# Where a recurrent scan scales its drive: one pass ahead of the loop, or a copy on ScalarE at the end of each step

## The chip, the cores and the metric

The kernel runs on one core of one Trainium2 chip. The metric is the device time of one execution in microseconds (us). Engines are called PE (TensorE), PEld (its weight loads), ACT (ScalarE), DVE (VectorE), POOL (GpSimd) and SP (SyncE, which issues the large transfers).

## What is computed

A scan over T = 32 time steps (FitzHugh-Nagumo neurons, a batch of 32 by 256 units) makes a sequence; a transformer layer with attention and a mixture of 8 experts works on that sequence afterwards. The change lies in the scan:

```python
def _derivative(q, p, drive, coupling, bias):
    i_couple = jnp.tanh(q) @ coupling.T
    dq = q - q ** 3 / 3.0 - p + drive + i_couple + bias
    dp = EPSILON * (q + ALPHA - BETA * p)
    return (dq, dp)

def _rk4_step(q, p, drive, coupling, bias):
    dq1, dp1 = _derivative(q, p, drive, coupling, bias)
    dq2, dp2 = _derivative(q + 0.5 * DT * dq1, p + 0.5 * DT * dp1, drive, coupling, bias)
    ...
    q_next = q + DT / 6.0 * (dq1 + 2 * dq2 + 2 * dq3 + dq4)
    q_next = jnp.clip(q_next, -CLAMP, CLAMP)
    return (q_next, p_next)
...
x = x + ffn(scan(cond_2048, cond_2048, x, coupling, bias), ...)
```

The drive of step t is row t of `x`. Each step has four stages in a chain, and each step needs the one before it.

## The kernel before

The state of a step is a tile of 128 partitions by 64 columns (two halves of 32 columns, one for each chunk of units). PE builds the four stage sums in four PSUM banks, `SUM_BANK[0..3]`, out of small matmuls: `couple(k)` multiplies the tanh of the state by the coupling (16 matmuls, L1067), `add` brings in one scaled tile (4 matmuls, L1055), and `close(k)` adds the cubic term `kap` last and signals `rk_mm`. In the records every matmul is there twice, so an `add` is 8 records and a `couple` 32. A fifth sum, `REST_BANK`, makes the slow variable.

Engines meet through counting semaphores: `rk_mm` (a stage sum is closed), `rk_act` and `rk_dve` (so many instructions of the step are done on ACT or DVE). One step runs like this. ACT waits for the closed sum and makes tanh and square (L538); DVE waits for the square and makes the cubic term (L744) and the state (L740); PE waits for tanh, couples, waits for the cubic term and closes the next sum. So a stage is a ring PE, ACT, DVE, PE. At the end of a step DVE makes `r_sb` (L771) and `q_scaled` (L773). ACT waits for `q_scaled`, copies it into the sequence (`trace`, with an address that depends on the step) and squares it (`sq_norm`).

The first stage of the next step is different, since its cubic term `kap1` (L753) comes from `q_scaled` and not from a closed sum. Its sum is put together on PE in this order: the drive row through a 128x128 matmul (L1075), `couple(0)`, `r_sb`, `q_scaled` with the coefficient `lin1`, and `kap1`. Behind it come the two matmuls of `square_sums` (L1038) and the second stage's terms. DVE makes `w_sb` (drive minus `r_sb`, L754) and from it three `lead` tiles (L737).

Ahead of the loop the drive (all 32 rows, one transfer of 1024 KB) is scaled and given its bias in place: half by POOL (L463), half by DVE (L717). PE, DVE and POOL, ACT start when the four transfers counted by `in_rk` have landed, the drive among them, and PE and DVE also wait for the two halves (`drive_ok`). ACT and DVE carry along the splitting of attention weights in each step (L542, L749); of these weights the rows for the first FIRST = 4 steps are loaded apart (`in_first`), the rest behind them (`in_attn`). Each of PE, DVE and ACT runs its own loop of one step for a round; ACT has two loops, 4 steps and 28. After the scan ACT loads the table of the square root (L567).

Of the kernel before, what the change touches and what calls it, by code (L numbers as in the profile page):

```python
# [14 lines left out]
ds = bass.ds  # L15

P = 128
STEPS = 1
# [38 lines left out]
def combine():  # L57
# [20 lines left out]
    "lin1": LAST + LAST / STAGE[0],  # L78
# [75 lines left out]
def build(nc, drive_in, x_tok, cond, coupling_t, coefs, bias, ln_w, ff_ln_w, wqkv, wo, gate_w, w1, w3, w2, table, out):  # L154
    ctx = ExitStack()
    with ctx:
# [36 lines left out]
        drive = sb("drive", [P, T, W])  # L193
# [57 lines left out]
        def rk():  # L251
            return rk_room.take(W)
# [5 lines left out]
        w_sb, r_sb = rk(), rk()  # L258
# [57 lines left out]
        in_rk, in_unit = sem("in_rk"), sem("in_unit")  # L316
        in_const = sem("in_const")
# [51 lines left out]
        DVE0, ACT0 = 2, 4  # L369
# [9 lines left out]
        DVE_AT = numbered("kap1 w lead2 lead3 lead4 kap2 q2 kap3 q3 kap4 q4 r qscaled")  # L379
        ACT_AT = numbered("tanh2 sq2 tanh3 sq3 tanh4 sq4 tanh1 sq1 trace norm")  # L380
# [19 lines left out]
        def _(sp):  # L400
# [4 lines left out]
            sp.dma_start(drive[:, 0:T, :], drive_in).then_inc(in_rk, 16)  # L405
            for signal, lo, hi in ((in_first, 0, FIRST), (in_attn, FIRST, T)):
                for (dst, _, n), src in zip(PIECES, (wqkv, wo)):
                    sp.dma_start(dst[:, lo * n:hi * n], src.rearrange("p a n -> p (a n)")[:, lo * n:hi * n]).then_inc(signal, 16)
            sp.dma_start(const[:, :], table).then_inc(in_const, 16)
# [44 lines left out]
        def _(pool):  # L454
# [4 lines left out]
            pool.wait_ge(in_rk, 16 * N_RK_IN)  # L459
            nc.gpsimd.tensor_scalar(bias_now, bias_sb, BETA, -ALPHA, ALU.mult, ALU.add).then_inc(bias_ok, 1)  # L460
            pool.wait_ge(bias_ok, 1)
            driven = drive[:, 0:T, :].rearrange("p t (c b) -> p c t b", c=DC)
            nc.gpsimd.tensor_scalar(driven[:, 0], driven[:, 0], BETA, bias_now[:, 0:1], ALU.mult, ALU.add).then_inc(drive_ok, 1)  # L463
# [55 lines left out]
        def _(act):  # L519
# [12 lines left out]
            def steps(r):  # L532
                for t in (r * STEPS + k for k in range(STEPS)):
# [10 lines left out]
                    for k in range(1, 4):  # L544
# [3 lines left out]
                        do(sq_sb, made, ACT.Square, scale=STAGE[k - 1])  # L548
                        if k <= len(PIECES):
                            high(k - 1)  # L550
# [7 lines left out]
                    do(sq_norm, q_scaled, ACT.Square, scale=LAST)  # L558

            act.wait_ge(in_first, 16 * N_ATTN)  # L560
            with act.Fori(0, FIRST // STEPS) as r:
                steps(r)
            act.wait_ge(in_attn, 16 * N_ATTN)
            with act.Fori(FIRST // STEPS, T // STEPS) as r:
                steps(r)
# [138 lines left out]
        def _(dve):  # L704
# [325 lines left out]
        def _(pe):  # L1030
# [11 lines left out]
            pe.wait_ge(drive_ok, 2)  # L1042
            pe.wait_ge(scale_ok, len(COEFFICIENTS))
            with pe.Fori(0, T // STEPS) as r:
                for t in (r * STEPS + k for k in range(STEPS)):
# [13 lines left out]
                    def couple(k):  # L1059
# [4 lines left out]
                        for c, to in itertools.product(range(DC), range(DC)):  # L1064
                            for j in range(QN):
# [3 lines left out]
                                   start=False, stop=False, skip_group_check=True)  # L1069
# [5 lines left out]
                    mm(bank[SUM_BANK[0]][:, 0:W], scale_of["w"], drive[:, ds(t, 1), :].rearrange("p a b -> p (a b)"),  # L1075
# [329 lines left out]
```

## Time and profile before

| | us |
|---|---|
| median of 3 runs (lowest, highest) | 657.32 (655.42, 660.61) |
| the profiled execution, its own time | 656.97 |
| its span, first to last instruction | 654.9 |
| scan, from the first stage sum's matmul to the last stage sum's tanh | 11.1 to 168.4 |
| PE busy, DVE busy, ACT busy in the span | 560.5, 300.6, 217.1 |

Times in a row are counted from the start of the span; 2.07 us lie outside of it. A row of the timeline gives start, duration, engine, line, operation, tiles, count, and in brackets how long the engine had been idle and what ended that. `SPq` rows are transfers being issued.

### The profile page before, as it was taken

The numbers are of one execution on the slowest core, as the hardware profiler recorded it, in microseconds if no ns is written. First come the engines' busy times: TensorE is split into PE (matmuls) and PEld (weight loads), VectorE is DVE, ScalarE is ACT, GpSimd is POOL, SyncE is SP. The second block draws the span as 40 slices with busy tenths as digits, with TensorE's granted clock in tenths as the row PEclk, the third lists the DMA queues.
The fourth block names the chain that finished last, engine by engine and source line by source line (L and its number), as shares of the span: only waits on it lengthen the run. The fifth ranks groups of instructions, "written<-read, shape, count | busy, mean of one in ns | idle before, by whom it ended". The sixth has DMA issues, their size and how long they took to land.

```text
span 654.9 us, 30459 instructions
## 1 busy us (share of the span) xinstructions
PE 560.5 (86%) x12643; PEld 455.4 (70%) x12644; DVE 300.6 (46%) x850; ACT 217.1 (33%) x675; POOL 121.7 (19%) x97
## 2 busy tenths in 40 slices
PE   2899999999696698979877833999999999999992
PEld 2788888888586687879777822466666666666662
DVE  2466666666487838758653265112222222122220
ACT  3344444444453544634632220112212112122120
POOL 1000000000053432514400002022322313213211
PEclk9799999999797898989996665899999999999997
DMA  8300000000400000000040062225655612112113
GB/s 302 139 1 0 0 0 0 0 0 0 170 0 3 1 1 2 2 3 0 1 168 1 1 236 93 73 59 157 200 184 172 220 24 32 18 30 32 16 24 81
DMA packets 21304, 40.03 MB, mean 61 GB/s; under 512 B 1936, under 2 KB 15504, under 8 KB 20880
## 3 DMA queue, kind: packets, MB, share of 16 engines
q1 hardware_dynamic: 16816, 33.53, 14.5%
q0 software_dynamic: 4464, 6.16, 5.6%
q8 instruction: 18, 0.29, 0.2%
q14 instruction: 6, 0.05, 0.0%
HBM read 34.44 MB, written 6.29 MB: 62 GB/s over the span
## 4 chain that ended last, share of the span: by engine, by line
PE 72%; issue 10%; DVE 8%; POOL 3%; ACT 3%; DMA 2%; POOLq 0%; SPq 0%; DVEq 0%; ACTq 0%
PE bank L1311 22%; PE bank L1055 13%; PE bank L1331 10%; PE bank L1067 7%; PE bank L1210 6%; PE bank L1320 3%; POOL work L475 3%; PE bank L1075 2%; DVE split_inputs L852 2%; PE bank L1133 2%; DVE work L818 1%; PE bank L1172 1%; DVE work L813 1%; PE bank L1195 1%; ACT split_inputs L606 1%
## 5 line engine op out<-in xcount | busy, mean ns | idle before, releaser
L1311 PE MATMUL bank<-work 128*128 x368 | 149.0, 549 | 2.0 <-ACT work L680 1.2
L1055 PE MATMUL bank<-work 128*32 128x64 f32 x5120 | 109.8, 227 | 3.2 <-issue 3.2
L1311 PEld LDWEIGHTS bank<-work 128*128 128x128 f32 x368 | 68.9, 194 | 57.7 <-issue 56.3
L475 POOL TENSOR_TENSOR work<-work 128x512 f32<-128x512 f32 x40 | 53.1, 1332 | 259.9 <-DVE work L818 259.9
L1055 PEld LDWEIGHTS bank<-work 128*32 128x32 f32 x5120 | 85.1, 112 | 4.0 <-issue 3.3
L1331 PE MATMUL bank<-work 128*128 x322 | 73.4, 380 | 0.5 <-ACT work L690 0.5
L1133 PE MATMUL bank<-split_inputs,split_weights 128*128 128x256 f32 x480 | 65.6, 299 | 4.4 <-DVE split_inputs L808 3.5
L538 ACT ACTIVATE work<-bank 128x64 f32<-128x64 f32 x256 | 43.3, 221 | 77.7 <-PE bank L1055 77.7
L1133 PEld LDWEIGHTS bank<-split_inputs,split_weights 128*128 128x128 f32 x480 | 63.4, 207 | 5.6 <-issue 4.4
L514 POOL DMA_INDIRECT sum<-work,target_i x23 | 36.4, 1584 | 163.8 <-DVE work L1015 160.8
L1331 PEld LDWEIGHTS bank<-work 128*128 128x128 f32 x322 | 59.4, 190 | 7.9 <-issue 0.8
L1067 PE MATMUL bank<-work 128*32 128x32 f32 x4096 | 62.4, 200 | 0.0
L586 ACT ACTIVATE work<-bank 64x512 f32<-64x512 f32 x80 | 47.4, 592 | 41.0 <-DVE work L813 39.5
L690 ACT ACTIVATE work<-bank 128x512 f32<-128x512 f32 x23 | 13.7, 597 | 134.7 <-PE bank L1320 134.7
L1067 PEld LDWEIGHTS bank<-work 128*32 128x32 f32 x4096 | 51.0, 112 | 3.8
L1004 DVE TENSOR_TENSOR work<-work,bank 128x448 f32<-128x448 f32 x46 | 28.6, 621 | 53.0 <-PE bank L1311 44.6
L1210 PE MATMUL bank<-split_weights,split_inputs 128*128 128x256 f32 x384 | 50.4, 293 | 0.0
L1210 PEld LDWEIGHTS bank<-split_weights,split_inputs 128*128 128x128 f32 x384 | 49.1, 201 | 0.0
L818 DVE TENSOR_TENSOR work<-work,const 128x512 f32<-128x512 f32 x40 | 41.6, 1044 | 10.6 <-ACT work L586 10.6
L1010 DVE COPY work<-bank 128x384 f32<-128x384 f32 x23 | 12.8, 557 | 72.6 <-PE bank L1320 72.6
L492 POOL DMA_INDIRECT work<-normed_rows,token_i x24 | 26.8, 1116 | 77.7 <-DVE target_i L993 59.6
L1015 DVE TENSOR_SCALAR work<-bank,slot_gate 128x256 f32<-128x256 f32 x23 | 11.1, 484 | 63.1 <-PE bank L1331 63.1
(142 smaller groups left out, 581.6 us busy)
## 6 DMA issues: line engine op xcount, KB each, us to landing
work<-w SPq DMA_DIRECT2D x24, 896.0 KB, 6.6
work<-wqkv SPq DMA_DIRECT2D x1, 2688.0 KB, 13.5
work<-wo SPq DMA_DIRECT2D x1, 1792.0 KB, 17.7
drive<-drive_in SPq DMA_DIRECT2D x1, 1024.0 KB, 6.1
normed_rows<-trace SPq DMA_DIRECT2D x1, 1024.0 KB, 11.3
trace<-x_tok SPq DMA_DIRECT2D x1, 1024.0 KB, 5.2
sum<-drive SPq DMA_DIRECT2D x1, 1024.0 KB, 4.7
work<-wqkv SPq DMA_DIRECT2D x1, 384.0 KB, 6.7
```

Of the source, the lines that this page charges most:

```text
L475: tt(rotated(hp), by_head(rope_a[:, hp % ROPE_BUFFERS, :]), by_head(swapped[:, hp % ROPE_BUFFERS, :]), ALU.add).then_inc(rot_ok, 1)
L514: nc.gpsimd.indirect_dma_start(out=sum_dram, out_offset=bass.IndirectOffsetOnAxis(ap=target_i[:, s:s + 1], axis=0), in_=y_sb[:, s % 2, :], ...
L538: nc.scalar.activation(out, src, func, **kw).then_inc(rk_act, 1)
L586: nc.scalar.activation(swapped[64 * half:64 * half + 64, hp % ROPE_BUFFERS, :], src, ACT.Copy).then_inc(swap_ok, 1)
L818: tt(by_t(half), by_t(half), sin_b, ALU.mult).then_inc(b_ok, 1)
L1004: tt(hidden[:, h * FH:(h + 1) * FH], silu[:, h * FH:(h + 1) * FH], bank[2 * h + 1][:, 0:FH], ALU.mult).then_inc(hidden_ok, 1)
L1055: last = mm(bank[to][own, 0:W], scale_of[scale][:, own], x, start=start, stop=stop, skip_group_check=True)
L1067: mm(bank[SUM_BANK[k]][j * B:(j + 1) * B, to * B:(to + 1) * B], coupling_sb[:, c, at_col:at_col + B], tanh_sb[:, c * B:(c + 1) * B], start ...
L1133: last = mm(out, stat_of(a), move_of(b), start=(at == 0), stop=(at == n - 1))
L1210: last = mm(bank[3][:, 0:D], o_hl[:, a, h, :], wo_hl[:, b, h, :], start=False, stop=(h == H - 1 and a == 1), skip_group_check=True)
L1311: last = mm(bank[2 * h + m][:, 0:FH], rows_t[:, c, :], weights(turn, (m * DC + c) * FF + h * FH, FH), start=(c == 0), stop=(c == DC - 1))
L1331: last = mm(bank[7][:, 0:D], hidden_t[:, f, :], weights(turn, 2 * DC * FF + f * D, D), start=(f == 0), stop=(f == FC - 1))
```

## The change

The drive is no longer scaled ahead of the loop. Only its first five rows belong to what the scan waits for at the start; the other 27 have a transfer of their own, issued behind the weights of the first four steps. ACT makes the scaled drive of a step, `drive_now`, in two copies of 32 columns (scale BETA, bias `bias_now`), at the end of the step before, behind `trace` and `sq_norm`; a row of zeros, set by POOL, stands for the step after the last. On PE the 128x128 matmul of the drive goes; the drive comes in as an `add` of `drive_now` behind `couple(0)` and `r_sb`, under a wait for all ACT instructions of the step before. The `lin1` term goes from PE: DVE makes `limited` (the clamped square plus a constant) behind `q_scaled`, and `kap1` becomes the product of the two. `square_sums` moves to the end of the step, and in the second stage `r_in_2` goes ahead of `lead2`. DVE and ACT loop over two steps for a round; PE keeps one.

```diff
-STEPS = 1
+STEPS = 2
+PE_STEPS = 1
...
-            sp.dma_start(drive[:, 0:T, :], drive_in).then_inc(in_rk, 16)
+            sp.dma_start(drive[:, 0:FIRST + 1, :], drive_in[:, 0:FIRST + 1, :]).then_inc(in_rk, 16)
             for signal, lo, hi in ((in_first, 0, FIRST), (in_attn, FIRST, T)):
...
+                if lo == 0:
+                    sp.dma_start(drive[:, FIRST + 1:T, :], drive_in[:, FIRST + 1:T, :]).then_inc(in_drive, 16)
...
             pool.wait_ge(in_rk, 16 * N_RK_IN)
+            nc.gpsimd.memset(drive[:, T, :], 0.0).then_inc(drive_ok, 1)
             nc.gpsimd.tensor_scalar(bias_now, bias_sb, BETA, -ALPHA, ALU.mult, ALU.add).then_inc(bias_ok, 1)
-            pool.wait_ge(bias_ok, 1)
-            driven = drive[:, 0:T, :].rearrange("p t (c b) -> p c t b", c=DC)
-            nc.gpsimd.tensor_scalar(driven[:, 0], driven[:, 0], BETA, bias_now[:, 0:1], ALU.mult, ALU.add).then_inc(drive_ok, 1)
...
+            act.wait_ge(bias_ok, 1)
+
+            def driven(t):
+                for c in range(DC):
+                    cols = slice(c * B, (c + 1) * B)
+                    yield nc.scalar.activation(drive_now[:, cols], drive[:, ds(t, 1), cols].rearrange("p a b -> p (a b)"), ACT.Identity,
+                                               scale=BETA, bias=bias_now[:, c:c + 1])
+
+            for ins in driven(0):
+                ins.then_inc(rk_act, 1)
...
+                        if loading:
+                            act.wait_ge(in_first, 16 * N_ATTN)
...
                     do(sq_norm, q_scaled, ACT.Square, scale=LAST)
-
-            act.wait_ge(in_first, 16 * N_ATTN)
+                    for ins in driven(t + 1):
+                        ins.then_inc(rk_act, 1)
...
-            dve.wait_ge(bias_ok, 1)
-            driven = drive[:, 0:T, :].rearrange("p t (c b) -> p c t b", c=DC)
-            ts(driven[:, 1], driven[:, 1], BETA, bias_now[:, 1:2], ALU.mult, ALU.add).then_inc(drive_ok, 1)
-            dve.wait_ge(drive_ok, 2)
+            dve.wait_ge(rk_act, 2)
+            ts(limited, sq_sb, CLAMP * CLAMP, -3.0 - 3.0 / STAGE[0], ALU.min, ALU.add).then_inc(rk_dve, 1)
...
-                    act_was("sq1")
                     dve.wait_ge(rk_dve, t * RK_DVE + DVE0)
-                    do("kap1", stt(kap, sq_sb, CLAMP * CLAMP, q_scaled, ALU.min, ALU.mult))
-                    do("w", tt(w_sb, drive[:, ds(t, 1), :].rearrange("p a b -> p (a b)"), r_sb, ALU.subtract))
+                    do("kap1", tt(kap, limited, q_scaled, ALU.mult))
+                    dve.wait_ge(rk_act, t * RK_ACT + ACT0)
+                    do("w", tt(w_sb, drive_now, r_sb, ALU.subtract))
...
+                    do("limited", ts(limited, sq_sb, CLAMP * CLAMP, -3.0 - 3.0 / STAGE[0], ALU.min, ALU.add))
...
-            pe.wait_ge(drive_ok, 2)
...
-                    mm(bank[SUM_BANK[0]][:, 0:W], scale_of["w"], drive[:, ds(t, 1), :].rearrange("p a b -> p (a b)"),
-                       start=True, stop=False, skip_group_check=True)
                     couple(0)
                     pe.wait_ge(rk_dve, t * RK_DVE + DVE0 + DVE_AT["r"] - RK_DVE)
                     add(SUM_BANK[0], "minus", r_sb)
-                    pe.wait_ge(rk_dve, t * RK_DVE + DVE0)
-                    add(SUM_BANK[0], "lin1", q_scaled)
+                    pe.wait_ge(rk_act, t * RK_ACT + ACT0)
+                    add(SUM_BANK[0], "w", drive_now)
                     close(0)
 
-                    pe.wait_ge(rk_act, t * RK_ACT + ACT0)
-                    square_sums(t)
                     add(REST_BANK, "r_in_r", r_sb, start=True)
                     add(REST_BANK, "q1_in_r", q_scaled)
+                    add(SUM_BANK[1], "r_in_2", r_sb, start=True)
                     dve_at("lead2")
-                    add(SUM_BANK[1], "w", lead2, start=True)
-                    add(SUM_BANK[1], "r_in_2", r_sb)
+                    add(SUM_BANK[1], "w", lead2)
...
                     close(3)
 
+                    square_sums(t)
                     dve_at("q4")
                     add(REST_BANK, "q4_in_r", q4, stop=True).then_inc(rest_mm, 1)
```

Three places show the order of instructions. ACT's rows at the end of a step, before: tanh and square of the last stage, the wait for `q_scaled` (`rk_dve`), the copy into `trace`, the square `sq_norm`, and the end of the round.

```order
L538 ACTIVATE work<-bank 128x64 [waits rk_mm]
L538 ACTIVATE work<-bank 128x64
L535 ISA
L538 REGISTER_ALU [waits rk_dve]
L538 ACTIVATE trace<-work 128x64
L538 ACTIVATE work<-work 128x64
L561 REGISTER_ALU
L561 COMPARE_AND_BRANCH
```

The same place now, in the first of the two steps of a round (L549 is the old L538):

```order
L549 ACTIVATE work<-bank 128x64 [waits rk_mm]
L549 ACTIVATE work<-bank 128x64
L546 ISA
L549 REGISTER_ALU [waits rk_dve]
L549 ACTIVATE trace<-work 128x64
L549 ACTIVATE work<-work 128x64
L538 ISA
L538 ACTIVATE work<-drive,work 128x32
L538 ISA
L538 ACTIVATE work<-drive,work 128x32
L556 ISA
L549 ACTIVATE work<-bank 128x64 [waits rk_mm]
```

Two copies of the drive (128x32 each) stand behind the square, and so behind the wait for `q_scaled`.

PE's rows at the head of a step, before: the drive's matmul, `couple(0)`, `r_sb`, `q_scaled`.

```order
L1075 MATMUL bank<-drive,work 128x64
L1061 ISA
L1067 MATMUL bank<-work 32x32 [waits rk_act]
L1067 MATMUL bank<-work 32x32 x15
L1078 ISA
L1055 MATMUL bank<-work 32x64 [waits rk_dve]
L1055 MATMUL bank<-work 32x64 x3
L1080 REGISTER_ALU
L1055 MATMUL bank<-work 32x64 [waits rk_dve]
L1055 MATMUL bank<-work 32x64 x3
```

And now (L1081 is the old L1067, L1069 the old L1055):

```order
L1081 MATMUL bank<-work 32x32 [waits rk_act]
L1081 MATMUL bank<-work 32x32 x15
L1090 ISA
L1069 MATMUL bank<-work 32x64 [waits rk_dve]
L1069 MATMUL bank<-work 32x64 x3
L1092 REGISTER_ALU
L1069 MATMUL bank<-work 32x64 [waits rk_act]
L1069 MATMUL bank<-work 32x64 x3
```

The 128x128 matmul is gone, and the third group waits for ACT where it waited for DVE.

PE's rows behind that, before: `kap1` closes the sum, then the square sums (L1038), then two groups into `REST_BANK` and the wait for `lead2`.

```order
L1047 REGISTER_ALU
L1055 MATMUL bank<-work 32x64 [waits rk_dve]
L1055 MATMUL bank<-work 32x64 x3
L1084 REGISTER_ALU
L1038 ISA [waits rk_act]
L1038 MATMUL bank<-work 32x1 x2
L1055 MATMUL bank<-work 32x64 x8
L1047 REGISTER_ALU
L1055 MATMUL bank<-work 32x64 [waits rk_dve]
```

And now:

```order
L1061 REGISTER_ALU
L1069 MATMUL bank<-work 32x64 [waits rk_dve]
L1069 MATMUL bank<-work 32x64 x15
L1061 REGISTER_ALU
L1069 MATMUL bank<-work 32x64 [waits rk_dve]
```

The square sums and their wait have left this place, and three groups (the two of `REST_BANK` and `r_in_2`) follow `kap1` with no wait between.

## Rows read from the trace of the kernel before

**Rows 1.** Stretches: length, busy time (count) by engine, PE's granted clock, DMA, GB/s.

```profile
27.20:168.40 141.20, 135.91 (x8820) 125.20 (x8820) 90.55 (x450) 65.87 (x360) 0.00 (x0) 1.00 0.00 0
11.00:16.30 5.30, 4.77 (x210) 4.49 (x211) 2.35 (x12) 1.46 (x8) 0.00 (x0) 1.00 1.00 429
```

**Rows 2.** Waits of the scan, 27.2 to 168.4 us: total us, times, longest.

```profile
ACT work L538 <- PE bank L1055: 64.3, 120, 0.7
```

**Rows 3.** Timeline of ACT over one step, from its tanh of the last stage.

```profile
102.37 0.34 ACT L538 ACTIVATE work<-bank 128x64 f32<-128x64 f32 x2 [0.69 <-PE bank L1055]
103.08 0.33 ACT L538 ACTIVATE trace<-work 128x64 f32 x1 [0.37 <-DVE work L773]
103.24 0.24 ACT L538 ACTIVATE work<-work 128x64 f32<-128x64 f32 x1
103.89 0.34 ACT L538 ACTIVATE work<-bank 128x64 f32<-128x64 f32 x2 [0.41 <-PE bank L1055]
...
105.03 0.34 ACT L538 ACTIVATE work<-bank 128x64 f32<-128x64 f32 x2 [0.55 <-PE bank L1055]
...
106.06 0.34 ACT L538 ACTIVATE work<-bank 128x64 f32<-128x64 f32 x2 [0.50 <-PE bank L1055]
107.10 0.34 ACT L538 ACTIVATE work<-bank 128x64 f32<-128x64 f32 x2 [0.69 <-PE bank L1055]
```

**Rows 4.** Timeline of DVE, the same step: `q_scaled` and `kap1`.

```profile
102.74 0.23 DVE L773 TENSOR_SCALAR work<-bank 128x64 f32<-128x64 f32 x1
103.23 0.23 DVE L753 SCALAR_TENSOR_TENSOR work<-work 128x64 f32<-128x64 f32 x1 [0.26 <-DVE work L773]
```

**Rows 5.** Timeline of PE and its weight loads, the same step.

```profile
101.98 0.29 PEld L1055 LDWEIGHTS bank<-work 128*32 128x32 f32 x16
...
102.61 0.43 PE L1075 MATMUL bank<-drive,work 128*128 x2 [0.18 <-issue]
...
104.25 0.46 PEld L1067 LDWEIGHTS bank<-work 128*32 128x32 f32 x32
...
105.68 0.72 PEld L1055 LDWEIGHTS bank<-work 128*32 128x32 f32 x48
...
106.34 0.40 PEld L1067 LDWEIGHTS bank<-work 128*32 128x32 f32 x32
```

**Rows 6.** Groups of the page: busy us, mean ns of one, idle before.

```profile
L538 ACT ACTIVATE work<-bank 128x64 f32<-128x64 f32 x256 | 43.3, 221 | 77.7 <-PE bank L1055 77.7
```

**Rows 7.** Timeline of the opening: landing, drive's scaling, first and second stage, an idle stretch.

```profile
8.74 0.26 ACT L527 ACTIVATE work<-work 128x64 f32<-128x64 f32 x1 [4.25 <-DMA drive<-drive_in]
...
9.10 1.67 POOL L463 TENSOR_SCALAR drive<-drive,work 128x1024 f32<-128x1024 f32 x1
9.26 0.26 ACT L531 ACTIVATE work<-work 128x64 f32<-128x64 f32 x1
...
13.05 0.34 ACT L538 ACTIVATE work<-bank 128x64 f32<-128x64 f32 x2 [3.54 <-PE bank L1055]
...
14.19 0.92 PEld L1055 LDWEIGHTS bank<-work 128*32 128x32 f32 x40
...
14.76 0.34 ACT L538 ACTIVATE work<-bank 128x64 f32<-128x64 f32 x2 [1.12 <-PE bank L1055]
...
19.00 1.17 PE L1055 MATMUL bank<-work 128*32 128x64 f32 x34 [3.16 <-issue]
```

**Rows 8.** Transfers of the page: KB, median us from issue to landing.

```profile
drive<-drive_in SPq DMA_DIRECT2D x1, 1024.0 KB, 6.1
...
work<-coupling_t SPq DMA_DIRECT2D x1, 256.0 KB, 2.6
```

**Rows 9.** Timeline: the issue of the drive's transfer.

```profile
2.60 0.43 SPq L405 DMA_DIRECT2D drive<-drive_in  x1
```

**Rows 10.** Timeline of ACT at the end of the scan.

```profile
169.25 0.24 ACT L538 ACTIVATE work<-work 128x64 f32<-128x64 f32 x1
169.51 1.28 ACT L567 ACT_TABLE_LOAD   x1
```

More of the change, by code:

```diff
@@ L77 @@
     "minus": -1.0 / BETA,
-    "lin1": LAST + LAST / STAGE[0],
     "kap1": -LAST / 3.0,
@@ L192, in build @@
         trace = sb("trace", [P, DC, TOK])
-        drive = sb("drive", [P, T, W])
+        drive = sb("drive", [P, T + 1, W])
         ln_sb = sb("ln_sb", [P, DC])
@@ L257, in build @@
         lead2, lead3, lead4 = rk(), rk(), rk()
-        w_sb, r_sb = rk(), rk()
+        w_sb, r_sb, limited, drive_now = rk(), rk(), rk(), rk()
         unit_sb = rk_room.take(P + 1)
@@ L316, in build @@
         in_rk, in_unit = sem("in_rk"), sem("in_unit")
+        in_drive = sem("in_drive")
         in_const = sem("in_const")
@@ L368, in build @@
         N_RK_IN = 4
-        DVE0, ACT0 = 2, 4
+        DVE0, ACT0 = 3, 6
         SUM_BANK, REST_BANK = (0, 1, 3, 4), 5
@@ L378, in build @@
         SCALED_BY_ACT = list(COEFFICIENTS.items())[1::2]
-        DVE_AT = numbered("kap1 w lead2 lead3 lead4 kap2 q2 kap3 q3 kap4 q4 r qscaled")
-        ACT_AT = numbered("tanh2 sq2 tanh3 sq3 tanh4 sq4 tanh1 sq1 trace norm")
+        DVE_AT = numbered("kap1 w lead2 lead3 lead4 kap2 q2 kap3 q3 kap4 q4 r qscaled limited")
+        ACT_AT = numbered("tanh2 sq2 tanh3 sq3 tanh4 sq4 tanh1 sq1 trace norm drive0 drive1")
         RK_DVE, RK_ACT = len(DVE_AT), len(ACT_AT)
@@ L531, in _, with steps @@
             nc.scalar.activation(sq_norm, q_start, ACT.Square).then_inc(rk_act, 1)
-            def steps(r):
+            act.wait_ge(bias_ok, 1)
[6 more added lines that the diff above has]
+                ins.then_inc(rk_act, 1)
+            def steps(r, loading=False):
                 for t in (r * STEPS + k for k in range(STEPS)):
@@ L558, in steps @@
                     do(sq_norm, q_scaled, ACT.Square, scale=LAST)
-            act.wait_ge(in_first, 16 * N_ATTN)
+                    for ins in driven(t + 1):
+                        ins.then_inc(rk_act, 1)
             with act.Fori(0, FIRST // STEPS) as r:
-                steps(r)
+                steps(r, loading=True)
             act.wait_ge(in_attn, 16 * N_ATTN)
+            act.wait_ge(in_drive, 16)
+            act.wait_ge(drive_ok, 1)
             with act.Fori(FIRST // STEPS, T // STEPS) as r:
@@ L1041, in _ @@
             pe.wait_ge(in_rk, 16 * N_RK_IN)
-            pe.wait_ge(drive_ok, 2)
             pe.wait_ge(scale_ok, len(COEFFICIENTS))
-            with pe.Fori(0, T // STEPS) as r:
-                for t in (r * STEPS + k for k in range(STEPS)):
+            with pe.Fori(0, T // PE_STEPS) as r:
+                for t in (r * PE_STEPS + k for k in range(PE_STEPS)):
                     def dve_at(name):
@@ L1068, in couple @@
                                    coupling_sb[:, c, at_col:at_col + B], tanh_sb[:, c * B:(c + 1) * B],
-                                   start=False, stop=False, skip_group_check=True)
+                                   start=(k == 0 and c == 0 and to == 0), stop=False, skip_group_check=True)
                     def close(k):
```

## The prediction, made before the changed kernel was run

> **What bounds the kernel now.** I read the stretches first, then the waits of the scan, then the timeline of one step. The scan takes from 11.1 to 168.4 us, nearly a quarter of the span, and the change lies wholly in it, so only this stretch is priced; the layer behind it is the same and starts earlier or later. PE seems full there (135.9 of 141.2 us, at a granted clock of 1.00) [rows 1], but the busy time of pipelined matmuls hides a ring of waits: ACT waits for a closed stage sum 120 times in 30 steps, 64.3 us in all [rows 2]. So a step is a chain of four latencies, and it is read off the starts of ACT's first activation in each stage: 102.37, 103.89, 105.03, 106.06, 107.10 [rows 3]. The step takes 4.73 us, its first stage 1.52, its second 1.14, its third 1.03.
>
> What ends last in the first stage: `q_scaled` runs from 102.74 to 102.97, `kap1` from 103.23 to 103.46 [rows 4], and 0.43 us later ACT has the closed sum (103.89). The same 0.4 us stands behind every closing: the weight loads of the last closing start at 101.98 [rows 5] and ACT starts at 102.37, 0.39 later; the remaining 0.04 to 0.06 is the signal's way to PE (tanh ends at 106.06 + 0.22 [rows 6] = 106.28, the coupling's loads start at 106.34 [rows 5]). So `kap1` closes this stage. PE's drive matmul (102.61, 0.43 us [rows 5]) delays `couple(0)`, but what is behind it is done when `kap1` comes.
>
> **The change, part by part.**
>
> *The drive's copies.* ACT's queue is in order, and the copies stand behind `trace` and `sq_norm`, which wait for `q_scaled`. PE may not add the drive, nor close the sum behind it, before the second copy has ended. `trace` starts at 103.08 and `sq_norm` at 103.24 [rows 3], 0.16 apart. No row shows an activation with a bias read from a tile; the nearest is `trace`, also with an address that follows the step: 0.33 us long, the next 0.16 behind it. With that, the copies start at 103.40 and 103.56 and the second ends at 103.88 (I take 0.32 for its length). Lower end: each is like the tanh and square from PSUM, 0.22 long [rows 6] and 0.12 apart (0.34 for two [rows 3]): 103.36, 103.48, end 103.70. Upper end: 0.33 each with no overlap: 103.40, 103.73, end 104.06. Then come 0.06 for the signal, one `add` of 8 weight loads ahead of `kap1`'s (48 loads in 0.72 us [rows 5], so 0.12), and 0.39 to ACT: 0.57 in all. ACT starts its second stage at 104.45 where it was 103.89: **+0.56 us a step** (+0.38 to +0.74).
>
> A rule of the Trainium skill speaks against these copies as well. "ScalarE: Activation LUTs", section What ACT_TABLE_LOAD costs, gives an activation 186 ns plus 0.833 ns a column, 93 ns more for each operand read from a tile, and an overlap of about 93 ns with the next; for `sq_norm` (64 columns) that is 239 ns, and the trace agrees with 0.24 us [rows 3]. By it a copy of 32 columns with a bias from a tile would take an estimated 307 ns, the second would end at 103.91, and the sum below would be 1 us higher.
>
> *The terms taken from PE.* The drive matmul and `lin1` cost nothing now, since `kap1` hides them; they give nothing back. If the copies were early, `kap1` would decide (rival 1).
>
> *`limited` and the loops.* `limited` follows `q_scaled` on DVE and needs only a square that is long there. `kap1` waits for it. Between the end of `q_scaled` and `kap1` lie 0.26 us now [rows 4], in which DVE closes its round; every second step drops that, every step adds `limited`. Either way `kap1` ends some 0.4 us before it is needed at 104.06 at the latest, so I cost this at nothing. Without that cover it would be worth half of 0.26 a step. ACT's rounds end while it waits for PE.
>
> *The second stage.* The square sums and PE's wait for them no longer stand between `kap1` and the second stage's terms. Before, `couple(1)` loads at 104.25 [rows 5], though tanh (103.89 + 0.22 + 0.06) allowed 104.17; the stage takes 1.14 where the third takes 1.03. The later `kap1` leaves PE idle, not late, and `w_sb` and the leads, which on DVE now also wait for the copies, start about 103.9 and are done before the square arrives. **-0.10 us a step.** The square sums now delay the `r_sb` sum at the end by about 0.1; `r_sb` has that to spare, as `q_scaled` (102.74 [rows 4]) starts when ACT's square has ended (102.37 + 0.34 [rows 3]).
>
> *Per step:* 0.56 - 0.10 = +0.46 us (+0.28 to +0.64). 31 steps have their drive made in the step before: **+14.3 us** (8.7 to 19.8). The first step belongs to the opening.
>
> *The opening.* ACT and the others start when the drive has landed, 8.74; POOL then scales half of it for 1.67 us, from 9.10; ACT has the first sum at 13.05 [rows 7]. Now 160 KB of drive are waited for instead of 1024. Its transfer is issued at 2.60 [rows 9]. The coupling's 256 KB took 2.6 us, the whole drive 6.1 [rows 8]: landing at 5.2 if like the coupling; at 6.7 if only the 864 KB that no longer stand ahead count, at the 429 GB/s of the fullest stretch [rows 1] (2.0 us from 8.74). I take 5.6, near the coupling, since it is the smaller transfer. From landing: `sq_norm` 0.52 later (9.26 against 8.74 [rows 7]), copies behind it as above, the second ending at +1.16, 0.06 for the signal, then `add`, `kap1` and the way to ACT at this stage's pace. PE is slower here: from the second closing's loads at 14.19 to ACT at 14.76 are 0.57 [rows 7], and I give the `add` 0.20. That is 2.0 us, so ACT has its first sum at 7.6 instead of 13.05: **-5.4 us** (-4.3 to -5.8). The bias, from POOL, is ready by then: POOL's pass over the drive starts at 9.10, 0.36 after landing, and the bias precedes it. ACT's wait for the first weights moves to behind the first square; those weights also have 864 KB fewer ahead.
>
> *The end.* The table of the square root loads right behind `sq_norm` (169.25 + 0.24, loads at 169.51 [rows 10]); two copies come between: **+0.4 us** (0.2 to 0.6).
>
> *Sum*, against the profiled execution's own 656.97 (0.35 below the median of 657.32): 656.97 - 5.4 + 14.3 + 0.4 = **666.3 us**. All low ends give 656.97 - 5.8 + 8.7 + 0.2 = 660.1, all high ends 656.97 - 4.3 + 19.8 + 0.6 = 673.1.
>
> **Rivals.**
>
> *1. The copies hide, and the step gets shorter.* The point is whether the second copy ends by about 103.20, early enough for PE to add the drive before `kap1`. Then `kap1` closes the stage and may come earlier by half of 0.26: -0.13 - 0.10 a step, -7.1 us in 31, with the opening -5.4 and the end +0.4: 644.9. For it speaks that ACT is idle between `sq_norm` and 103.89. Against it: 103.20 is before `sq_norm` starts, and the order puts the copies behind it. 0.05.
>
> *2. The copies are cheap.* 0.22 long and 0.12 apart, with a full gain at the opening: about 660, which can't be told from no change. For it: they are half as wide as any row here. Against it: the address and the bias. 0.26.
>
> *3. The opening's gain is lost.* PE stands idle for 3.16 us until 19.00 in the first step, and the trace names no engine as cause [rows 7]. If that ends when the loads are through, and not so many us after PE came to that place, then PE goes on at 19 as before: 656.97 + 14.3 + 0.4 = 671.7. For it: a wait without an engine behind it may hang on the loads. Against it: the DMA engines are just as full in the stretch before (share 1.00 [rows 1]), and PE ran through that. 0.09.
>
> **How the numbers follow.** My forecast, the copies deciding the first stage and the opening's gain kept, has 0.60, and 666.3 is its time. About 1% (6.6 us) is what a measurement of this kernel can tell from no change. Of the forecast's 0.60 some 0.05 falls below 663.9, with rival 2 that is 0.31 for the same; the remaining 0.55 and rival 3 are 0.64 for slower; rival 1 is 0.05 for faster. The range leaves out rival 1 and the outermost of the high ends: 659 to 672.
>
> **What would show it.** In the changed profile ACT's copies should start about 0.16 and 0.32 us behind `sq_norm`, ACT's wait for the first sum should grow by 0.4 to 0.7 us, and the starts of ACT's first and second stage should lie 1.9 to 2.3 us apart; the second stage should take about 1.04. A step should last about 5.2 us. ACT's first tanh should start near 5.6 and its first sum come near 7.6. The prediction is wrong if PE's wait ahead of the drive's `add` is not ended by ACT, if the copies take under 0.1 us each of ACT's time, or if PE, with more idle time in each step, is granted less clock in the scan.

## The result, and the profile of the changed kernel

The changed kernel takes 667.02 us (median of 4 runs, 665.81 to 667.52), the kernel before beside it 658.38 (655.42 to 660.61). The ratio is 1.0131, with a 95% interval of 1.0097 to 1.0166: slower by about 1.3%. The profiled execution took 665.81, with a span of 663.7.

The waits of the scan, 27 to 177 us (us in total, times, longest). The first row answers to [rows 2]:

```profile
ACT work L549 <- PE bank L1069: 63.3, 116, 0.7
PEld bank L1069 <- ACT work L538: 23.6, 29, 0.8
PE bank L1069 <- ACT work L538: 18.9, 29, 0.7
...
DVE work L768 <- ACT work L538: 15.7, 29, 0.6
```

The rows behind the first are new: once in each step PE, its weight loads and DVE wait for L538, the copies of the drive. The step in which they do so, as a timeline of ACT, answers to [rows 3]:

```profile
100.39 0.34 ACT L549 ACTIVATE work<-bank 128x64 f32<-128x64 f32 x2 [0.69 <-PE bank L1069]
101.10 0.31 ACT L549 ACTIVATE trace<-work 128x64 f32 x1 [0.37 <-DVE work L788]
101.26 0.24 ACT L549 ACTIVATE work<-work 128x64 f32<-128x64 f32 x1
101.41 0.52 ACT L538 ACTIVATE work<-drive,work 128x32 f32 x2
102.47 0.34 ACT L549 ACTIVATE work<-bank 128x64 f32<-128x64 f32 x2 [0.55 <-PE bank L1069]
...
103.51 0.34 ACT L549 ACTIVATE work<-bank 128x64 f32<-128x64 f32 x2 [0.44 <-PE bank L1069]
...
105.57 0.34 ACT L549 ACTIVATE work<-bank 128x64 f32<-128x64 f32 x2 [0.69 <-PE bank L1069]
```

The first stage takes 2.08 us (100.39 to 102.47) where it took 1.52, the second 1.04 where it took 1.14, and the step 5.18 where it took 4.73. The two copies stand between `sq_norm` and the closed sum. DVE in the same step, `kap1` (L766) and `w_sb` (L768):

```profile
101.12 0.23 DVE L766 TENSOR_TENSOR work<-work 128x64 f32<-128x64 f32 x1
101.95 0.23 DVE L768 TENSOR_TENSOR work<-work 128x64 f32<-128x64 f32 x1 [0.61 <-ACT work L538]
```

PE's weight loads, with the `add` of the drive at their head:

```profile
101.97 0.72 PEld L1069 LDWEIGHTS bank<-work 128*32 128x32 f32 x48 [0.81 <-ACT work L538]
```

`kap1` is ready at 101.35. PE still waits until 101.97, 0.04 behind the second copy's end at 101.93; it then adds the drive and closes, and ACT has the sum 0.50 later.

The opening, where [rows 7] stood:

```profile
6.27 0.26 ACT L528 ACTIVATE work<-work 128x64 f32<-128x64 f32 x1 [1.79 <-DMA drive<-drive_in]
...
6.95 0.52 ACT L538 ACTIVATE work<-drive,work 128x32 f32<-128x32 f32 x2
...
8.24 0.34 ACT L549 ACTIVATE work<-bank 128x64 f32<-128x64 f32 x2 [0.77 <-PE bank L1069]
...
15.44 0.87 PE L1069 MATMUL bank<-work 128*32 128x64 f32 x24 [3.86 <-issue]
```

and the end of the scan, where [rows 10] stood:

```profile
178.14 0.34 ACT L549 ACTIVATE work<-bank 128x64 f32<-128x64 f32 x2 [0.70 <-PE bank L1069]
...
179.16 0.52 ACT L538 ACTIVATE work<-drive,work 128x32 f32 x2
179.69 1.28 ACT L583 ACT_TABLE_LOAD   x1
```

The difference of the two profiled spans, 663.7 - 654.9 = 8.8 us, splits at these marks. The first sum comes 4.8 us earlier (8.24 for 13.05). From there to the last stage's tanh of the last step it takes 169.9 us (to 178.14) where it took 155.3 (to 168.39): +14.6. From that tanh to the table load are 1.55 us where 1.12 were: +0.4. Behind the table load lie 484.0 us where 485.4 lay: -1.4. The sum is +8.8. The granted clock did not fall with PE's longer idle times; this is the stretch of the steps (length, busy time of PE, PEld, DVE, ACT and POOL, granted clock, DMA share, GB/s):

```profile
27.00:176.00 149.00, 125.14 (x8389) 111.29 (x8382) 89.48 (x460) 75.53 (x403) 0.00 (x0) 1.00 0.00 0
```

Earlier in the scan it did fall, in both kernels, behind the idle stretch of the first step: to about 0.5, the 1.2 GHz level. It stayed there for less time in the changed kernel (first row) than in the kernel before (second row):

```profile
15.44:18.80 3.36, 2.89 (x120) 2.41 (x120) 0.68 (x4) 1.12 (x6) 0.00 (x0) 0.53 0.95 403
19.00:25.00 6.00, 6.00 (x242) 5.71 (x245) 1.95 (x10) 1.57 (x10) 0.00 (x0) 0.50 0.52 198
```

### The profile page after: what moved, and what is told of

It reads as the page before. It is cut to its first block, busy times and chain, and to the rows that moved or that the text cites. A ratio compares the mean times of both kernels' runs of the same rounds, so it can differ in the third digit from the quotient of the medians.

```text
span 663.7 us, 30334 instructions
## 1 busy us (share of the span) xinstructions
PE 552.8 (83%) x12579; PEld 444.2 (67%) x12580; DVE 303.3 (46%) x882; ACT 231.1 (35%) x740; POOL 120.1 (18%) x97
## 3 DMA queue, kind: packets, MB, share of 16 engines
q1 hardware_dynamic: 16960, 33.53, 14.3%
## 4 chain that ended last, share of the span: by engine, by line
PE 67%; issue 10%; DVE 9%; ACT 7%; POOL 2%; DMA 1%; ACTq 0%; POOLq 0%; DVEq 0%
PE bank L1322 21%; PE bank L1069 13%; PE bank L1342 10%; PE bank L1221 6%; PE bank L1081 5%; PE bank L1144 3%; PE bank L1331 3%; ACT work L538 2%; DVE split_inputs L867 2%; POOL work L476 2%; ACT work L549 2%; DVE work L833 1%; DVE work L828 1%; PE bank L1206 1%; ACT split_inputs L622 1%
## 5 line engine op out<-in xcount | busy, mean ns | idle before, releaser
L1069 PE MATMUL bank<-work 128*32 128x64 f32 x5120 | 111.5, 225 | 24.1 <-ACT work L538 20.1
L1069 PEld LDWEIGHTS bank<-work 128*32 128x32 f32 x5120 | 83.7, 111 | 31.2 <-ACT work L538 25.5
L1144 PE MATMUL bank<-split_inputs,split_weights 128*128 128x256 f32 x480 | 67.5, 305 | 4.5 <-DVE split_inputs L823 3.5
L1081 PE MATMUL bank<-work 128*32 128x32 f32 x4096 | 60.5, 200 | 11.7 <-ACT work L528 6.6
L549 ACT ACTIVATE work<-bank 128x64 f32<-128x64 f32 x256 | 43.3, 221 | 76.1 <-PE bank L1069 76.1
L1144 PEld LDWEIGHTS bank<-split_inputs,split_weights 128*128 128x128 f32 x480 | 65.3, 212 | 5.7 <-issue 4.5
L1081 PEld LDWEIGHTS bank<-work 128*32 128x32 f32 x4096 | 47.5, 113 | 19.9 <-ACT work L549 10.1
```

The lines of the kernel that those rows point to most:

```text
L549: nc.scalar.activation(out, src, func, **kw).then_inc(rk_act, 1)
L1069: last = mm(bank[to][own, 0:W], scale_of[scale][:, own], x, start=start, stop=stop, skip_group_check=True)
L1081: mm(bank[SUM_BANK[k]][j * B:(j + 1) * B, to * B:(to + 1) * B], coupling_sb[:, c, at_col:at_col + B], tanh_sb[:, c * B:(c + 1) * B], start ...
L1144: last = mm(out, stat_of(a), move_of(b), start=(at == 0), stop=(at == n - 1))
```

## The experiments

The theory was that the place of the copies sets the first stage: behind `sq_norm` they end too late for PE. If so, the same copies elsewhere in ACT's queue should give the loss back, and more. The rivals were that the loss comes from the two-step loops or the moved terms on PE. Steps and stages below are taken between starts of ACT's first activations, averaged over the scan from about the third step on.

### Where the copies stand

**Copies behind the third stage.** ACT makes the next step's drive right behind the tanh and square of its third sum, under a semaphore of its own, so PE and DVE wait for the copies alone. PE got a wait for `sq_norm` ahead of the square sums.

```diff
                         do(sq_sb, made, ACT.Square, scale=STAGE[k - 1])
+                        if k == 3:
+                            for ins in driven(t + 1):
+                                ins.then_inc(copied, 1)
...
                     do(sq_norm, q_scaled, ACT.Square, scale=LAST)
-                    for ins in driven(t + 1):
-                        ins.then_inc(rk_act, 1)
...
-                    pe.wait_ge(rk_act, t * RK_ACT + ACT0)
+                    pe.wait_ge(copied, t * DC + DC)
                     add(SUM_BANK[0], "w", drive_now)
...
+                    pe.wait_ge(rk_act, t * RK_ACT + ACT0)
                     square_sums(t)
```

> The changed kernel with one thing moved: the two copies of the next step's drive stand behind tanh and square of the third stage, where ACT is idle, and PE and DVE wait for them by a semaphore of their own. My theory (the copies, last in ACT's queue, close the first stage) expects the stage to be closed by kap1 instead: in the changed kernel kap1 starts 0.73 us after the last stage's tanh in the second step of a round and 0.88 in the first, ends 0.23 later, and a closing takes 0.43 more, so a first stage of 1.39 and 1.54 us instead of 2.08, a step of 4.56 instead of 5.18: 31 x 0.62 = 19 us less, and 0.4 at the end, about 647.5 us against 667.0, faster than the kernel before too. Rival, that it is PE's added drive group behind the coupling that lengthens the stage, wherever ACT makes the copies: the stage stays near 2.0 us and the time above 663.

It took 650.77 us (648.66 to 653.28), ratio 0.9897 (0.9866 to 0.9929): faster than the kernel before, but 3 us over what was expected. The first stage takes 1.56 us and the step 4.66. The rest lies in the end of the step: `r_sb` starts 0.33 us behind the last tanh, where it is 0.24 in the changed kernel (100.63 against 100.39). The edit itself had brought a wait in there, so the next run took it away.

**The same without that wait.** The square sums of a step read `sq_norm` of the step before, and by then PE has already waited for a later tanh, which ACT makes behind it.

```diff
-                    pe.wait_ge(rk_act, t * RK_ACT + ACT0)
                     square_sums(t)
```

> early_copies without the wait that I had put ahead of the square sums on PE (the wait for the third stage's tanh stands earlier in PE's queue and implies it). In early_copies r_sb starts 0.33 us behind the last stage's tanh and q_scaled 0.47, in the changed kernel 0.24 and 0.38. If that wait is the cause, now that nothing later covers it, 31 x 0.09 = 2.9 us less: 647.9, step 4.57 instead of 4.66. Rival, that r_sb is late for another reason (the copies on ACT, or the leads): unchanged, 650.8.

It took 647.32 us (646.59 to 650.23), ratio 0.9849 (0.9816 to 0.9882). The timeline of ACT in this kernel:

```profile
99.90 0.34 ACT L549 ACTIVATE work<-bank 128x64 f32<-128x64 f32 x2 [0.28 <-PE bank L1070]
100.61 0.32 ACT L549 ACTIVATE trace<-work 128x64 f32 x1 [0.37 <-DVE work L789]
100.77 0.24 ACT L549 ACTIVATE work<-work 128x64 f32<-128x64 f32 x1
101.30 0.34 ACT L549 ACTIVATE work<-bank 128x64 f32<-128x64 f32 x2 [0.29 <-PE bank L1070]
...
103.37 0.34 ACT L549 ACTIVATE work<-bank 128x64 f32<-128x64 f32 x2 [0.50 <-PE bank L1070]
103.59 0.53 ACT L538 ACTIVATE work<-drive,work 128x32 f32 x2
104.40 0.34 ACT L549 ACTIVATE work<-bank 128x64 f32<-128x64 f32 x2 [0.28 <-PE bank L1070]
```

The copies are as long as before (0.53 for two) and cost nothing: the sum of the fourth stage comes 0.28 us behind them. The first stage takes 1.40 here and 1.54 in the next step, in turn, and the step 4.57 on average. DVE shows why the two differ. `kap1` is L767; first in this step, then in the next:

```profile
100.41 0.18 DVE L789 TENSOR_SCALAR work<-work 128x64 f32<-128x64 f32 x1
100.63 0.23 DVE L767 TENSOR_TENSOR work<-work 128x64 f32<-128x64 f32 x1
...
104.91 0.18 DVE L789 TENSOR_SCALAR work<-work 128x64 f32<-128x64 f32 x1
105.27 0.22 DVE L767 TENSOR_TENSOR work<-work 128x64 f32<-128x64 f32 x1 [0.17 <-DVE work L789]
```

From `limited` to `kap1` are 0.22 us, or 0.36 where DVE closes its round in between: with the copies gone from the chain, the closing of a round is worth 0.14 us.

What the extra wait had cost stands in PE's weight loads at the end of a step. With the wait (the first kernel of the two):

```profile
100.10 0.16 PEld L1070 LDWEIGHTS bank<-work 128*32 128x32 f32 x8
100.31 0.20 PEld L1054 LDWEIGHTS bank<-work 128*32 128x32 f32 x4
```

and without it:

```profile
99.51 0.16 PEld L1070 LDWEIGHTS bank<-work 128*32 128x32 f32 x8
99.62 0.20 PEld L1054 LDWEIGHTS bank<-work 128*32 128x32 f32 x4
```

The square sums (L1054) start 0.21 us behind the group ahead of them with the wait and 0.11 without. `sq_norm` of the step before had ended over 3 us earlier, so nobody was waited for; the 0.10 is the price of the wait itself. It delays `r_sb`, and the step: 4.658 against 4.566.

**Copies ahead of `trace`.** Two places forward only, behind ACT's wait for `q_scaled`; first with the extra wait, then without it.

```diff
                     dve_at("qscaled")
+                    for ins in driven(t + 1):
+                        ins.then_inc(copied, 1)
                     do(trace[:, :, :].rearrange("p c (b t) -> p c b t", t=T)[:, :, :, ds(t, 1)],
...
                     do(sq_norm, q_scaled, ACT.Square, scale=LAST)
-                    for ins in driven(t + 1):
-                        ins.then_inc(rk_act, 1)
...
```

> The changed kernel with the two copies between the wait for q_scaled and the copy into the sequence, so two places earlier in ACT's queue; semaphore of their own. My theory expects the first stage shorter by the two places (0.16 and 0.15 us), 1.77 instead of 2.08 us, 31 x 0.31 = 9.6 us less: about 657.4 us. Rival, that the length is a signal's way or PE's and not the place in the queue: unchanged, 667.

> copies_before_trace without the wait that I had put ahead of the square sums; early_copies_2 showed that wait to delay q_scaled by 0.09. Theory of the queue: the first stage now 0.31 shorter than in the changed kernel, 1.77 instead of 1.91 in copies_before_trace, a step of 4.87: 667.0 - 9.6 = 657.4. Rival: two places in the queue are worth only the 0.17 that copies_before_trace showed: 5.01, 661.

With the wait: 661.28 us (659.6 to 665.0), ratio 1.0059 (1.0031 to 1.0087), first stage 1.91. Without it: 659.32 us (656.03 to 662.64), ratio 1.0016 (0.9989 to 1.0044), first stage 1.81. So the two places are worth 0.27 us a step (2.08 to 1.81), a little less than the 0.31 of `trace` and `sq_norm` that went ahead, and in the whole the loss against the kernel before is gone: the step is still 0.20 longer (4.91 for 4.72), and the opening's gain covers that. The timeline of ACT without the wait:

```profile
99.73 0.34 ACT L549 ACTIVATE work<-bank 128x64 f32<-128x64 f32 x2 [0.69 <-PE bank L1069]
100.46 0.53 ACT L538 ACTIVATE work<-drive,work 128x32 f32 x2 [0.39 <-DVE work L788]
...
101.54 0.34 ACT L549 ACTIVATE work<-bank 128x64 f32<-128x64 f32 x2 [0.26 <-PE bank L1069]
```

The closed sum follows the copies' end by 0.55 us (100.99 to 101.54), as in the changed kernel (101.93 to 102.47): it still hangs on them.

### What a copy costs

The copies lose their bias, and with it the operand read from a tile; the function goes from Identity to Copy with it, and the kernel leaves the bias out of the drive. Everything else stays.

```diff
-                    yield nc.scalar.activation(drive_now[:, cols], drive[:, ds(t, 1), cols].rearrange("p a b -> p (a b)"), ACT.Identity,
-                                               scale=BETA, bias=bias_now[:, c:c + 1])
+                    yield nc.scalar.activation(drive_now[:, cols], drive[:, ds(t, 1), cols].rearrange("p a b -> p (a b)"), ACT.Copy,
+                                               scale=BETA)
```

> The changed kernel with the copies as plain scaled copies, without the bias that is read from a tile (the bias is left out of the drive, so this computes something else). By the rule that an operand read from a tile costs 93 ns, each copy takes 0.21 us instead of 0.305 and they start 0.12 apart instead of 0.21, so the second ends 0.19 us earlier and the scan is 31 x 0.19 = 5.9 us shorter: about 661 us. Rival, that the address taken from the loop counter makes the copies long: unchanged lengths, 667.

It took 660.28 us (659.46 to 663.45), ratio 1.0049 (1.0026 to 1.0072); the step is 5.00. ACT:

```profile
103.11 0.24 ACT L549 ACTIVATE work<-work 128x64 f32<-128x64 f32 x1
103.26 0.33 ACT L538 ACTIVATE work<-drive 128x32 f32 x2
104.14 0.34 ACT L549 ACTIVATE work<-bank 128x64 f32<-128x64 f32 x2 [0.55 <-PE bank L1069]
```

The pair takes 0.33 us instead of 0.52, and the sum comes 0.55 behind it as ever. All copies of this kernel (nanoseconds least, median, most; first and last start):

```profile
L538 ACT ACTIVATE work<-drive x66: 212/213/215, 7.4 to 173.4; 128x32 f32 x64, 128x32 f32<-128x32 f32 x2
```

and all of the changed kernel:

```profile
L538 ACT ACTIVATE work<-drive,work x66: 304/305/307, 7.0 to 179.4; 128x32 f32 x64, 128x32 f32<-128x32 f32 x2
```

The operand from the tile is 92 ns of the 305, twice in a row on the path: the step falls by 0.18. The change of the function was not tried alone, so strictly the 92 ns belong to both.

### The loops

Back to one step for a round in the changed kernel, as below, and four steps for a round (`STEPS = 4`) in the kernel with early copies and without the extra wait.

```diff
-STEPS = 2
+STEPS = 1
```

> The changed kernel with DVE's and ACT's loops back at one step for a round. My theory: kap1 has 0.3 us and more to spare in the changed kernel, so closing a round costs nothing there: 667 within 1 us, step 5.18. Rival, that the two-step loops are worth what DVE idles at the end of a round (0.15 us in 16 steps more): 669.5.

> early_copies_2 with DVE's and ACT's loops at four steps for a round. In early_copies the steps alternate between 4.59 and 4.73 us, and kap1 starts 0.14 later behind limited where DVE closes a round. Where kap1 closes the stage, a closing of a round should cost 0.14 us: 8 fewer of them, 1.1 us less than early_copies_2. In the changed kernel, where the copies close it, one step for a round cost nothing (one_step_loops). Rival: the loops' length does not matter here either, same as early_copies_2.

With one step the changed kernel takes 665.84 us (665.46 to 667.78), ratio 1.0134 (1.0096 to 1.0173), and the step 5.185 as before: the loops neither cost nor give anything while the copies decide. With early copies and four steps it is 645.90 us (644.3 to 648.76), ratio 0.9815 (0.9782 to 0.9848); three steps in four take 4.50 and the fourth 4.64. This is the lowest median that was run, 1.9% below the kernel before; its interval overlaps with that of two steps for a round, but the steps tell the two apart (4.54 against 4.57 on average).

### The square sums and the second stage

The prediction had the second stage shorter because the square sums no longer stand ahead of its terms. In the changed kernel they go back there, with the wait that they had:

```diff
                     close(0)
 
+                    pe.wait_ge(rk_act, t * RK_ACT + ACT0)
+                    square_sums(t)
                     add(REST_BANK, "r_in_r", r_sb, start=True)
...
-                    square_sums(t)
                     dve_at("q4")
```

> The changed kernel with the square sums (and PE's wait for them) back behind the first closing. My theory: the second stage goes from 1.03 back to 1.12 us, 31 x 0.08 = 2.5 us more: 669.5. Rival, that the shorter second stage comes from r_in_2 moved ahead of lead2 or from lin1 gone: 1.03 as it is, 667.

The median came near what was expected, 669.02 us (666.4 to 671.17), ratio 1.0171 (1.0138 to 1.0204), but not for the reason given. The second stage still takes 1.03, and the step 5.185:

```profile
103.24 0.34 ACT L549 ACTIVATE work<-bank 128x64 f32<-128x64 f32 x2 [0.55 <-PE bank L1069]
...
104.28 0.34 ACT L549 ACTIVATE work<-bank 128x64 f32<-128x64 f32 x2 [0.45 <-PE bank L1069]
```

In its profile the third step's first sum is 0.74 us later than in the changed kernel (25.46 for 24.72) and the last stage's tanh 0.79 (178.93 for 178.14), so the steps between add nothing. The rest of the 2 us between the medians need not come from this edit: the two intervals overlap, and the six runs go from 666.40 us at a mean granted clock of 0.931 to 671.17 at 0.919. With `r_in_2` also behind `lead2` again, nothing changed either:

```diff
-                    add(SUM_BANK[1], "r_in_2", r_sb, start=True)
                     dve_at("lead2")
-                    add(SUM_BANK[1], "w", lead2)
+                    add(SUM_BANK[1], "w", lead2, start=True)
+                    add(SUM_BANK[1], "r_in_2", r_sb)
```

> square_sums_back with r_in_2 behind lead2 again, so that the second stage's terms on PE stand as in the kernel before. If the place of r_in_2 is what shortened the second stage, it goes from 1.03 to 1.12; if the late drive group is (kap1 long ready, so that what follows it on PE is prepared), it stays at 1.03.

One run took 667.69 us; second stage 1.03, step 5.185. Then the same move in the kernel before: the square sums go to the end of the step, and their wait goes.

```diff
-                    pe.wait_ge(rk_act, t * RK_ACT + ACT0)
-                    square_sums(t)
                     add(REST_BANK, "r_in_r", r_sb, start=True)
...
                     close(3)
 
+                    square_sums(t)
```

> The kernel before with one part of the change alone: the square sums at the end of the step and PE's wait ahead of them gone (the waits for tanh in between imply it). square_sums_back left the changed kernel's second stage at 1.03, so there the place of the square sums is worth nothing. Theory A: in the kernel before, where kap1 comes last, the square sums and their wait do stand in the way of the second stage: 1.12 goes to 1.03, 31 x 0.09 = 2.8 us less than before, about 655.5. Theory B: the second stage is shorter in the changed kernel for another reason (lin1 gone, the late drive group): 1.12 stays, no change from before.

It took 658.20 us (655.03 to 659.33), ratio 0.9988 (0.9965 to 1.0012): no change, yet not because nothing moved. ACT in one step of this kernel:

```profile
101.58 0.34 ACT L538 ACTIVATE work<-bank 128x64 f32<-128x64 f32 x2 [0.69 <-PE bank L1055]
...
103.19 0.34 ACT L538 ACTIVATE work<-bank 128x64 f32<-128x64 f32 x2 [0.49 <-PE bank L1055]
...
104.22 0.34 ACT L538 ACTIVATE work<-bank 128x64 f32<-128x64 f32 x2 [0.44 <-PE bank L1055]
```

DVE's `kap1` in it:

```profile
102.44 0.23 DVE L753 SCALAR_TENSOR_TENSOR work<-work 128x64 f32<-128x64 f32 x1 [0.27 <-DVE work L773]
```

PE's weight loads for the drive's matmul and for `couple(0)`:

```profile
101.92 0.30 PEld L1075 LDWEIGHTS bank<-drive,work 128*128 128x128 f32 x2 [0.34 <-issue]
102.28 0.35 PEld L1067 LDWEIGHTS bank<-work 128*32 128x32 f32 x32
```

The second stage falls to 1.03, as the prediction's mechanism says, but the first stage grows to 1.61. PE ends its step 0.1 later with the square sums there, so the drive's matmul loads 0.34 us behind the last tanh (0.24 before: 102.61 in [rows 5] less 102.37), `couple(0)` comes 0.1 later as well, and the closed sum 0.52 behind `kap1` (102.67 to 103.19) where it was 0.43. The gain of 0.09 is paid back in the next stage; the step stays at 4.71.

### The opening

The whole drive in one transfer again, in the place of the short one:

```diff
-            sp.dma_start(drive[:, 0:FIRST + 1, :], drive_in[:, 0:FIRST + 1, :]).then_inc(in_rk, 16)
+            sp.dma_start(drive[:, 0:T, :], drive_in[:, 0:T, :]).then_inc(in_rk, 16)
...
-                    sp.dma_start(drive[:, FIRST + 1:T, :], drive_in[:, FIRST + 1:T, :]).then_inc(in_drive, 16)
```

> The changed kernel with the whole drive in one transfer that all wait for at the start, as before. First sum 1.97 us behind the landing, as in the changed kernel: landing 8.74, first sum 10.7 instead of 8.24, 2.5 us more: 669.5. Rival, that the stretch in the first step in which PE stands still (11.6 to 15.4 us in the changed kernel, 16.2 to 19.0 before) ends when the loads let it: then the first step ends as late as in the changed kernel and the time stays 667.

It took 669.56 us (668.57 to 672.9), ratio 1.0184 (1.014 to 1.0228): 2.5 us over the changed kernel. Its timeline of the opening:

```profile
8.91 0.26 ACT L526 ACTIVATE work<-work 128x64 f32<-128x64 f32 x1 [4.57 <-DMA drive<-drive_in]
...
10.88 0.34 ACT L547 ACTIVATE work<-bank 128x64 f32<-128x64 f32 x2 [0.78 <-PE bank L1066]
...
17.26 0.96 PE L1066 MATMUL bank<-work 128*32 128x64 f32 x26 [3.71 <-issue]
```

The scan starts 2.64 us later, with landing to first sum 1.97 us in both kernels. So of the 4.8 us that the opening gained, 2.6 are the shorter transfer, and 2.2 the rest of the change, in which the pass over the drive goes and two copies come. PE's idle stretch ends at 17.26, not at 15.44: it moves with the start, if not by all of it.

## Why the prediction was right or wrong, step by step

- **The copies decide the first stage: right, in place and size.** +0.56 a step was worked out, 2.08 less 1.52 came. The kernels that move or shorten the copies agree: the first stage follows the end of the second copy, until it is early enough for `kap1`.
- **How they overlap: wrong in two parts that cancelled.** The copies were put at 0.16 and 0.32 us behind `sq_norm`'s start, the second 0.32 long, ending 0.64 behind. They start 0.15 and 0.36 behind it, are 0.305 long and end at 0.67: the second overlaps the first by 0.1, not half. The way from there to ACT was put at 0.57 and took 0.54. The run without the bias measures the operand from a tile at 92 ns, with the function changed as well. By that the trace agrees with the rule of the Trainium skill ("ScalarE: Activation LUTs", section What ACT_TABLE_LOAD costs), which gives 93; the estimate from it, 307 ns and an end 0.03 later, was the closer of the two for the copies.
- **The second stage: the term was right (-0.10), its cause wrong.** The step that failed is "the square sums and PE's wait for them no longer stand between `kap1` and the second stage's terms". Put back there, they cost nothing in the changed kernel; taken from there in the kernel before, they give 0.09. PE's weight loads show where the 0.09 lies. The square sums' first load starts 0.22 us behind that of `kap1` in the kernel before, and 0.12 with the sums put back (means over the scan). So with the sums put back the terms behind `kap1` are through when the tanh arrives: `couple(1)` loads 0.28 behind ACT's start (103.24 to 103.52), as in the changed kernel (102.47 to 102.75), where it is 0.36 in the kernel before (103.89 to 104.25). Why the wait ahead of the square sums is shorter there is argued, not shown: behind a late drive `kap1` has long been ready. `r_in_2` too was put back without effect; the missing `lin1` was not tried alone.
- **`limited`, `lin1`, the drive's matmul and the loops at nothing: right while the copies are late.** One-step loops left the step at 5.185. `kap1` ends 0.58 us ahead of the second copy. `lin1` and the drive's matmul were not put back alone.
- **The square sums' 0.1 on `r_sb`: right in both kernels**, 0.24 behind the last tanh in the changed kernel. In the changed kernel `q_scaled` has that to spare (0.38 behind the tanh, 0.37 before, [rows 3, 4]). What was missed is that PE's later end also delays the next `couple(0)`, which only the kernel before shows, since there no copy covers it.
- **31 steps: +14.3 worked out. +14.6 came between the first sum and the last tanh, but out of other parts.** The last 30 steps gave +14.1 (155.51 us for 141.44, 0.47 a step, as worked out). The step ahead of them gave -0.6 instead of +0.46 (17.20 to 22.63, before 20.96 to 26.95): its mean granted clock was 0.87, and 0.65 in the kernel before, as the stretch at about 0.5 ended earlier. What the prediction took as unchanged, the first step from its first sum on, gave +1.05 (8.24 to 17.20, before 13.05 to 20.96), 0.70 of it by a longer idle stretch. That these two nearly cancel is luck.
- **The opening: a size was off.** The landing was put at 5.6, near the coupling's 2.6 us. The 160 KB landed at 6.27, 3.6 us behind their issue at 2.61. From landing to first sum 2.0 us were worked out and 1.97 came. So -4.8 for -5.4.
- **The end: +0.4, as worked out.**
- **The layer behind the scan: -1.4 us that no step had.** The prediction took it as the same. Nothing in it was changed, and 665.81 is the lowest of the changed kernel's four runs, 1.2 below their median. PE's clock is a likely cause: from 189 us on the changed kernel had a granted clock of 0.92 and 405.1 us of PE busy in 474.7, the kernel before from 179 us on 0.91 and 406.4 in 475.9. No run tried it.
- **The sum: closer than its terms.** +9.3 was added up and +8.8 came in the profiled execution. The misses of the opening (+0.6), of the steps (+0.3) and of the layer (-1.4) offset each other in part, and that is luck.
- **The signs: one was off.** ACT's wait for the first sum was to grow by 0.4 to 0.7 us; it grew from 0.41 ([rows 3]) to 0.55, since the copies themselves fill 0.52 us of ACT's time. The first stage (2.08), the second (1.04), the step (5.18) and ACT as the end of PE's wait came as said.
- **Rival 1, the copies hide.** Not this kernel, but one edit away: behind the third stage they hide. The rival's price was too good, 644.9 for 647.32. It took half of 0.26 a step for the loops, and closing a round is worth 0.14, half of it 0.07. With four-step loops it is 645.90.
- **Rival 2, cheap copies:** 0.22 long and 0.12 apart is what they are without the bias, and 660 was its time; that kernel took 660.28. Its step fits too (+0.28); that the whole fits so closely is partly luck, as its first sum came 4.5 us earlier than before and not 5.8.
- **Rival 3, the opening's gain lost:** the idle stretch ended at 15.44, not at 19, and with the later start of the single transfer at 17.26. A fixed end by the loads is out. But the stretch also grew, 3.16 us to 3.86, and in the kernel with early copies and without the extra wait to 4.53, ending at 15.35. So it is no fixed length either. The traces have a candidate: one packet of 16 KB on the DMA queue q8, which the profile lists as instruction, lies in the stretch in all 13 profiles, and PE goes on 1.2 to 1.5 us behind its end. In the changed kernel PE stands from 11.58 to 15.44 and the packet runs from 13.06 to 14.02; in the kernel before PE stands from 15.84 and the packet runs from 16.72 to 17.72. That speaks for PE waiting for its own instructions (the DMA share there is 0.99); but the next such packet (19.56 to 20.52) stops nothing, and no run was made to test it, so the cause is not shown.

## What to carry to other kernels

An engine that works its queue in order does free work only where its queue is idle and the consumer is not yet waiting: the same two copies cost 0.56 us a step behind the last result and nothing one stage earlier, where ACT was waiting anyway. Price a move by what the moved instruction now stands behind, and ask what becomes last in each stage that it leaves and enters; the square sums gave 0.09 in one stage and took it back in the next. Work that costs nothing under a late instruction (here the loop's closing) has its price again as soon as that instruction is moved away.

## What the runs showed that was not expected

- A wait on PE that was long fulfilled cost about 0.1 us a step: 4.658 against 4.566 us a step, 650.77 against 647.32 us in the whole, of which 31 steps are 2.9.
- The idle stretch of PE in the first step, with no engine named as its cause, is 3.16 us in the kernel before, 3.86 in the changed one and 2.88 to 4.53 over all 13 profiles. It is PE's longest idle time in the scan, and in every one of them a 16 KB packet of the queue listed as instruction lies in it.
- The 160 KB behind the coupling's 256 KB took 3.6 us from issue to landing, longer than those 256 KB took before (2.6, [rows 8]).
